# Layer-1 attention's value product grouped by key tile instead of query tile

## The chip, the cores and the metric

The kernel runs on one core of a Trainium2 chip. The metric is the device time in microseconds of one execution. A core has TensorE (the page calls its matmuls PE and its weight loads PEld), VectorE (DVE), ScalarE (ACT), GpSimd (POOL) and the queue engine SP.

## What is computed

Two transformer layers with adaptive layer norm, on x of 4 batches, 512 tokens and 256 channels. Layer 0 has attention with 16 heads of 16 channels that share one key and value head, and a feed-forward part that picks 8 of 64 expert biases. Layer 1 has attention with 16 heads of 128 channels, with an RMS norm on queries and keys, and a gated feed-forward part whose weights are looked up in a table of 16 values. The change concerns layer 1's attention alone, which the reference writes so:

```python
scores = jnp.einsum('bhqd,bhkd->bhqk', q, k) * scale
mask = k_idx > q_idx
scores = jnp.where(mask[None, None], -jnp.inf, scores)
attn = jax.nn.softmax(scores.astype(jnp.float32), axis=-1).astype(q.dtype)
out = jnp.einsum('bhqk,bhkd->bhqd', attn, v)
```

The mask is causal: a query attends only to keys at or before its own place. With 512 tokens in four tiles of 128, query tile t needs key tiles 0 to t, so a head has ten pairs of a query tile and a key tile.

## The kernel before, in words

The kernel is written engine by engine, with semaphores. Each engine has its own list of instructions, whose order is written out by hand, and executes it in that order.

Layer 1's attention goes in 16 rounds: 4 groups of 4 heads, and in each group the 4 batches. A round (the function round1, once for each engine) has two parts.

In the **projection part** TensorE multiplies the normed input by the group's weights, split in a high and a low half (mm3, L278 to L280), into 12 bank tiles. ACT copies them out (L755) to qk and v1. TensorE then does the output projection of the round before (out_proj1, the same lines). DVE takes statistics of queries and keys (L1022), works out the scale and applies it (L1041), adds the round before to x (L1008, L1011), and TensorE turns queries and keys (L1332), which ACT copies to qT and kT (L760).

In the **attention part** a round has 16 items: head h = 0 to 3, and in each head query tile t = 0 to 3. For an item, TensorE multiplies the query tile by key tiles 0 to t (L1342, 128 to 512 columns, float32) and adds the mask (L1343). DVE finds the negative maximum (L1054). ACT takes the exponential and its sum (L776). DVE takes the reciprocal (L1059) and normalizes (L1049). Three items later TensorE turns the probabilities, one 128 x 128 tile after the other (L1353), into bank 5 or 6, and ACT copies the t + 1 turned tiles to pT1 in one activation (L769). pT1 has two buffers, by h % 2.

When the fourth item of a head has been turned, and the first item of the next head behind it, TensorE does the **value product** of the head (L1364). It waits for ACT's last copy (ev1) and for DVE to have read bank 7 after the head before (o1_lo). For each query tile t it adds the key tiles 0 to t: ten products of 128 moving columns, with v1's key tile as the weights, into columns t * 128 to t * 128 + 127 of bank 7. The last one raises pv1. ACT then copies the bank to oH1 (L785), and DVE subtracts that from the bank for the low half oL1 (L1064). After the last head of a round TensorE goes on to the projections of the next round, or at the end of a group to out_proj1.

In pT1 the ten turned tiles of a head lie by query tile: t's tiles start at t (t + 1) / 2 and are next to each other, so ACT's output is one run.

SP loads the next round's normed input (hH, hL) after the projections of a round. POOL builds the feed-forward weights through most of the layer.

Of the kernel before, what the change touches and what calls it, by code (L numbers as in the profile page):

```python
# [24 lines left out]
P = 128  # L25
NB = 4
SEQ = 512
QT = SEQ // P
# [4 lines left out]
HD1 = 128  # L33
# [42 lines left out]
CHAIN = 49  # L76
VW = 32
LAG1 = 3
SCORE_BANKS = (3, 4, 2)


# [47 lines left out]
def build(nc, a, out):  # L129
# [7 lines left out]
    with ExitStack() as top:  # L137
# [7 lines left out]
        def sb(stack, name, shape, dt=F32):  # L145
            return stack.enter_context(nc.sbuf_tensor(name, shape, dt))

        bank = [top.enter_context(nc.psum_tensor(f"bank{i}", [P, 512], F32)) for i in range(8)]
# [82 lines left out]
        s1 = ExitStack()  # L231
# [8 lines left out]
        qT = sb(s1, "qT", [P, HG, SEQ])  # L240
        kT = sb(s1, "kT", [P, HG, SEQ])
        v1 = sb(s1, "v1", [P, QT, HG * HD1])
        pT1 = sb(s1, "pT1", [P, 2, QT * (QT + 1) // 2 * P])
        oH1 = sb(s1, "oH1", [P, HG, SEQ], F32R)
        oL1 = sb(s1, "oL1", [P, HG, SEQ], F32R)

# [359 lines left out]
        def _(act):  # L606
# [142 lines left out]
            def round1(it, norm=False):  # L749
                act.wait_ge(tr_pe, it * 2 * QT)  # L750
                act.wait_ge(pv1, it * HG)
                for u in range(3 * QT):
                    act.wait_ge(p1_pe, it * 3 * QT + u + 1)
                    dst = qk[:, u // 2, u % 2, :] if u < 2 * QT else v1[:, u - 2 * QT, :]
                    act.activation(dst, bank[u % 3][:, :], ACT.Copy).then_inc(p1_act, 1)  # L755
                for u in range(2 * QT):
                    act.wait_ge(tr_pe, it * 2 * QT + u + 1)
                    t = u // 2
                    dst = (qT, kT)[u % 2][:, :, t * P:(t + 1) * P]
                    act.activation(dst, bank[u % 3][:, :].rearrange("p (h t) -> p h t", h=HG), ACT.Copy,  # L760
                                   scale=1.0 if u % 2 else gqk[:, 2:3]).then_inc(tr_act, 1)
                for s in range(ITEMS + LAG1 + 2):
                    i = s - LAG1
                    if 0 <= i < ITEMS:
                        h, t = i // QT, i % QT
                        act.wait_ge(t1_pe, it * ITEMS + i + 1)
                        act.wait_ge(pv1, it * HG + max(h - 1, 0))
                        at = t * (t + 1) // 2 * P
                        act.activation(pT1[:, h % 2, at:at + (t + 1) * P], bank[5 + i % 2][:, 0:(t + 1) * P],  # L769
                                       ACT.Copy).then_inc(ev1, 1)  # L770
                    if s < ITEMS:
                        i = s
                        n = (i % QT + 1) * P
                        act.wait_ge(max1, it * ITEMS + i + 1)
                        act.wait_ge(t1_pe, it * ITEMS + max(i - 3, 0))
                        act.activation(probs[:, i % 4, 0:n], bank[SCORE_BANKS[i % 3]][:, 0:n], ACT.Exp,  # L776
                                       bias=negmax[:, i:i + 1], accum_out=sums[:, i:i + 1]).then_inc(exp1, 1)
                    if norm and s == NORM_PARTS:
                        norm_f1.act_scale(act, 0, 1)
                    i = s - LAG1 - 2  # L780
                    if i >= 0 and i % QT == QT - 1:
                        h = i // QT
                        act.wait_ge(pv1, it * HG + h + 1)
                        act.wait_ge(y1_pe, it * 2)
                        act.activation(oH1[:, h, :], bank[7][:, :], ACT.Copy).then_inc(o1_hi, 1)  # L785
# [328 lines left out]
        def _(pe):  # L1114
# [55 lines left out]
            for j, (l, c) in enumerate(((0, GA), (0, GB), (1, GA), (1, GB))):  # L1170
                for k in range(KT):
                    last = pe.matmul(bank[5][j * VW:(j + 1) * VW, 0:D], sc[:, l, k, :], wmod[:, l, k, c * D:(c + 1) * D],
                                     start=(k == 0), stop=(k == KT - 1))
            last.then_inc(rows_pe, 1)
            for k in range(KT):
                last = pe.matmul(bank[3][VW:2 * VW, :], sc[:, 0, k, :], wmod[:, 0, k, SB * D:(CB + 1) * D],
                                 start=(k == 0), stop=(k == KT - 1))
# [57 lines left out]
            for s in range((NB - 1) * SLOTS0 + AFTER + CHAIN):  # L1235
                for i, b in at(s, TURN, SLOTS0):
# [4 lines left out]
                    if b == i == 0:  # L1241
# [6 lines left out]
                              stop=True).then_inc(st_pe, 1)  # L1248
                for i, b in at(s, 0, SLOTS0):
                    g, (j, h, heads) = i // GU, UNITS[i % GU]  # L1250
                    t = QT - 1 - j
# [10 lines left out]
                    for c in range(heads):  # L1262
                        q = (g * HG + h + c) * SEQ + t * P
                        pe.matmul(to[:, c, :], qst[0:SHIFT, q:q + P], kst[0:SHIFT, b * SEQ:b * SEQ + w],  # L1264
                                  start=(c == 0), stop=False)
                    pe.matmul(to[:, :, t * P:], identb[:, :], maskb[:, :, :].to_broadcast([P, heads, P]), start=False,  # L1266
                              stop=True).then_inc(s0_pe, 1)
                for i, b in at(s, VALUE, SLOTS0):
                    if i % GU in ENDS:
                        g, k = i // GU, ENDS[i % GU]  # L1270
# [5 lines left out]
                        for h in range(HG):  # L1276
                            last = pe.matmul(bank[5][h * VW:(h + 1) * VW, k * P:], vS[:, b * QT + k, :], pT0[k][:, h, :],  # L1277
                                             start=(k == 0), stop=(k == QT - 1))
# [28 lines left out]
            def round1(g, it, first):  # L1307
                pe.wait_ge(w1_lo, g * (3 * KT + HG) + (3 * KT if first else 3 * KT + HG))
                pe.wait_ge(h1_loaded, (it + 1) * 32)
                pe.wait_ge(exp1, it * ITEMS)  # L1310
                for u in range(3 * QT):

                    t, c = (u // 2, u % 2) if u < 2 * QT else (u - 2 * QT, 2)
                    if u >= 3:
                        pe.wait_ge(p1_act, it * 3 * QT + u - 2)
                    else:
                        pe.wait_ge(tr_act, it * 2 * QT)
                    rows = slice(t * P, (t + 1) * P)
                    for k in range(KT):
                        w = c * KT + k  # L1320
                        last = mm3(pe, bank[u % 3][:, :], hH[:, k, rows], hL[:, k, rows], wgH[:, w, :], wgL[:, w, :],
                                   k == 0, k == KT - 1)
                    last.then_inc(p1_pe, 1)
                if not first:
                    out_proj1(it - 1)
                pe.wait_ge(p1_act, (it + 1) * 3 * QT)
                for u in range(2 * QT):
                    pe.wait_ge(qk_norm, it * 2 * QT + u + 1)
                    if u >= 3:
                        pe.wait_ge(tr_act, it * 2 * QT + u - 2)  # L1330
                    for h in range(HG):
                        last = pe.transpose(bank[u % 3][:, h * P:(h + 1) * P],  # L1332
                                            qk[:, u // 2, u % 2, h * HD1:(h + 1) * HD1], identf[:, :])
                    last.then_inc(tr_pe, 1)
                for s in range(ITEMS + LAG1 + 1):
                    if s < ITEMS:
                        i, h, t = s, s // QT, s % QT
                        n = (t + 1) * P
                        if i < QT:
                            pe.wait_ge(tr_act, it * 2 * QT + 2 * (t + 1))  # L1340
                        pe.wait_ge(exp1, it * ITEMS + max(i - 2, 0))
                        pe.matmul(bank[SCORE_BANKS[i % 3]][:, 0:n], qT[:, h, t * P:n], kT[:, h, 0:n], start=True, stop=False)  # L1342
                        pe.matmul(bank[SCORE_BANKS[i % 3]][:, t * P:n], identb[:, :], maskb[:, 0, :], start=False,  # L1343
                                  stop=True).then_inc(s1_pe, 1)
                    i = s - LAG1
                    if 0 <= i < ITEMS:
                        t = i % QT
                        if i == 0:
                            pe.wait_ge(x1_add, it * 2)
                        pe.wait_ge(nrm1, it * ITEMS + i + 1)  # L1350
                        pe.wait_ge(ev1, it * ITEMS + max(i - 1, 0))
                        for k in range(t + 1):
                            last = pe.transpose(bank[5 + i % 2][:, k * P:(k + 1) * P],  # L1353
                                                probs[:, i % 4, k * P:(k + 1) * P], identf[:, :])
                        last.then_inc(t1_pe, 1)
                    i = s - LAG1 - 1
                    if 0 <= i and i % QT == QT - 1:
                        h = i // QT
                        pe.wait_ge(ev1, it * ITEMS + i + 1)
                        pe.wait_ge(o1_lo, it * HG + h)  # L1360
                        for t in range(QT):
                            for k in range(t + 1):
                                at = (t * (t + 1) // 2 + k) * P
                                last = pe.matmul(bank[7][:, t * P:(t + 1) * P], v1[:, k, h * HD1:(h + 1) * HD1],  # L1364
                                                 pT1[:, h % 2, at:at + P], start=(k == 0), stop=(k == t))
                        last.then_inc(pv1, 1)

            def rounds1(g):
# [88 lines left out]
```

## Time and profile before

| | us |
|---|---|
| time, median of 3 runs | 1378.33 |
| lowest and highest of them | 1376.38, 1378.66 |
| the profiled execution's own time | 1382.27 |
| its span | 1380.5 |
| PE busy | 1231.5 (89%) |
| PEld busy | 946.4 (69%) |
| DVE busy | 962.3 (70%) |
| ACT busy | 707.0 (51%) |
| POOL busy | 552.5 (40%) |

The mean granted TensorE clock over the span was 0.942 of full speed. The busy time of a group is the time in which at least one of its records is open; records of TensorE overlap, and their ends are modelled. A matmul in float32 has two records. The chain that ended last is followed back from the last instruction, at each step to what released it. "Idle before" is the time that an engine stood still just ahead of an instruction, with what ended it.

### The profile page before, as it was taken

What the parts mean: (1) busy time and instruction counts of PE and PEld (TensorE: products, weight loads), DVE (VectorE), ACT (ScalarE), POOL (GpSimd) and SP (SyncE); (2) the same over time, 40 slices, a digit from 0 to 9 for tenths busy, and PEclk for the clock granted to TensorE, in tenths of its full rate; (3) what the DMA queues carried; (4) which work ended last, traced back from release to release, by engine and by line L of the source; (5) the groups of instructions that cost most, each with busy time, mean ns of one, the idle gap of its engine ahead of it and who ended that gap; (6) DMA issues with size and microseconds to landing.
All of it is one profiled execution on the core that took longest, in us unless ns stands there. A gap on an engine that the chain in (4) does not pass through costs nothing.

```text
span 1380.5 us, 24347 instructions
## 1 busy us (share of the span) xinstructions
PE 1231.5 (89%) x7708; PEld 946.4 (69%) x7708; DVE 962.3 (70%) x2821; ACT 707.0 (51%) x1639; POOL 552.5 (40%) x509
## 2 busy tenths in 40 slices
PE   6889888886469999999989999999998999999998
PEld 5435454443447787777877877778786788777787
DVE  5766777765467868778778678686677676675553
ACT  3354645455336456465464565554564654645442
POOL 0200000000038988898889888887802200000000
PEclk9799898888579999999999999999999999999999
DMA  6411011001110002101102001012001100000000
GB/s 216 123 30 46 24 43 55 24 32 62 61 55 23 32 11 101 41 0 41 41 10 91 21 27 39 8 38 96 4 30 62 34 32 23 8 0 1 16 16 31
DMA packets 31893, 56.85 MB, mean 41 GB/s; under 512 B 7096, under 2 KB 23328, under 8 KB 31312
## 3 DMA queue, kind: packets, MB, share of 16 engines
q1 hardware_dynamic: 27696, 42.93, 9.3%
q0 software_dynamic: 2976, 8.90, 2.2%
q10 hardware_dynamic: 1152, 4.19, 0.8%
q8 instruction: 31, 0.51, 0.1%
q14 instruction: 38, 0.31, 0.1%
HBM read 44.23 MB, written 11.66 MB: 40 GB/s over the span
## 4 chain that ended last, share of the span: by engine, by line
PE 54%; DVE 29%; issue 9%; ACT 5%; DMA 1%; SPq 1%; DVEq 0%; ACTq 0%
PE bank L1364 11%; PE bank L1342 7%; PE bank L278 6%; PE bank L280 6%; PE bank L279 6%; DVE qkst L1022 5%; DVE qk L1041 4%; PE bank L1353 4%; PE bank L1332 2%; DVE negmax L968 2%; PE bank L1277 2%; PE bank L1246 2%; DVE negmax L1054 2%; ACT hN L326 2%; PE bank L1264 1%
## 5 line engine op out<-in xcount | busy, mean ns | idle before, releaser
L574 POOL TENSOR_SCALAR gtmp<-gidx,lut 128x344 f32<-128x344 int32 (+2 forms) x210 | 302.8, 1442 | 21.3
L577 POOL TENSOR_TENSOR gacc<-gacc,gtmp 128x344 f32<-128x344 f32 (+2 forms) x210 | 183.4, 874 | 17.5
L1342 PE MATMUL bank<-kT,qT 128*128 128x128 f32 (+3 forms) x512 | 179.8, 442 | 9.4 <-ACT probs L776 9.4
L1364 PE MATMUL bank<-pT,v 128*128 128x128 f32 x1280 | 155.5, 277 | 12.3 <-ACT pT L769 12.3
L776 ACT ACTIVATE probs<-bank,negmax 128x128 f32<-128x128 f32 (+3 forms) x256 | 135.6, 530 | 53.6 <-DVE negmax L1054 50.9
L1054 DVE TENSOR_REDUCE negmax<-bank 128x1 f32<-128x128 f32 (+3 forms) x256 | 123.6, 485 | 54.9 <-PE bank L1343 53.5
L1364 PEld LDWEIGHTS bank<-pT,v 128*128 128x128 f32 x1280 | 148.0, 192 | 16.2 <-DVE oL L1064 14.9
L968 DVE TENSOR_REDUCE negmax<-bank 128x1 f32<-128x512 f32 (+3 forms) x176 | 108.9, 636 | 67.5 <-PE bank L1266 66.6
L1022 DVE BATCH_NORM_STATS2 qkst<-qk 128x6 f32<-128x128 f32 x512 | 110.2, 281 | 61.7 <-issue 61.6
L278 PE MATMUL bank<-wgH,hL 128*128 128x512 f32 x384 | 152.9, 398 | 0.2 <-issue 0.2
L280 PE MATMUL bank<-wgH,hH 128*128 128x512 f32 x384 | 153.0, 399 | 0.0
L279 PE MATMUL bank<-wgL,hH 128*128 128x512 f32 x384 | 152.3, 397 | 0.0
L769 ACT ACTIVATE pT<-bank 128x128 f32<-128x128 f32 (+3 forms) x256 | 111.1, 437 | 50.8 <-PE bank L1353 50.7
L567 POOL DMA_DIRECT2D gidx<-in_idx_gate x4 | 2.2, 542 | 336.8 <-DMA h_saved<-wft 336.8
L1049 DVE TENSOR_SCALAR probs<-probs,rsum 128x128 f32<-128x128 f32 (+3 forms) x256 | 123.8, 483 | 7.7
L755 ACT ACTIVATE qk<-bank 128x512 f32<-128x512 f32 x128 | 76.6, 600 | 99.1 <-PE bank L280 99.0
L1353 PE MATMUL bank<-identf,probs 128*128 128x128 f32 x640 | 113.1, 279 | 13.6 <-DVE probs L1049 10.3
L1353 PEld LDWEIGHTS bank<-identf,probs 128*128 128x128 f32 x640 | 69.9, 141 | 62.5 <-DVE probs L1049 29.2
L727 ACT ACTIVATE pT<-bank 128x384 f32<-128x384 f32 (+1 forms) x112 | 58.5, 535 | 84.9 <-PE bank L1247 79.7
L1041 DVE TENSOR_TENSOR qk<-qk,sm 128x512 f32<-128x512 f32 x128 | 97.6, 832 | 0.5
L1064 DVE TENSOR_TENSOR oL<-bank,oH 128x512 fp32r<-128x512 f32 x64 | 44.2, 690 | 76.4 <-ACT oH L785 76.3
L1342 PEld LDWEIGHTS bank<-kT,qT 128*128 128x128 f32 x512 | 77.7, 192 | 16.8 <-ACT probs L776 14.2
(215 smaller groups left out, 2707.2 us busy)
## 6 DMA issues: line engine op xcount, KB each, us to landing
hH<-h_saved SPq DMA_DIRECT2D x16, 512.0 KB, 3.8
hL<-h_saved SPq DMA_DIRECT2D x16, 512.0 KB, 4.8
qst<-q_parts SPq DMA_DIRECT2D x96, 64.0 KB, 2.3
wg<-in_wqkv SPq DMA_DIRECT2D x4, 1536.0 KB, 8.3
gate<-gates POOLq DMA_DIRECT2D x4, 512.0 KB, 7.0
wo<-in_wo SPq DMA_DIRECT2D x4, 512.0 KB, 9.1
out<-x SPq DMA_DIRECT2D x8, 256.0 KB, 2.1
wmod<-in_wmod SPq DMA_DIRECT2D x1, 1536.0 KB, 10.7
```

The costliest lines, as they stand in the source:

```text
L278: pe.matmul(o, wL, mH, start=start, stop=False)
L279: pe.matmul(o, wH, mL, start=False, stop=False)
L280: return pe.matmul(o, wH, mH, start=False, stop=stop)
L574: link(pool.tensor_scalar(tmp if j else acc, part, float(j), lut1[0:rows, j:j + 1], ALU.is_equal, ALU.mult))
L577: link(pool.tensor_tensor(acc, acc, tmp, ALU.add))
L968: dve.tensor_reduce(negmax[:, to:to + (heads - 1) * QT + 1:QT], bank[S_BANKS[(b * SLOTS0 + i) % 3]][:, 0:heads * w].rearrange("p (h k) -> ...
L1022: last = dve.bn_stats(qkst[:, u * HG + h, :], qk[:, u // 2, u % 2, h * HD1:(h + 1) * HD1])
L1041: dve.tensor_tensor(rows, rows, r.to_broadcast([P, HG, HD1]), ALU.mult).then_inc(qk_norm, 1)
L1054: dve.tensor_reduce(negmax[:, i:i + 1], bank[SCORE_BANKS[i % 3]][:, 0:n], AX.X, ALU.max, negate=True).then_inc(max1, 1)
L1342: pe.matmul(bank[SCORE_BANKS[i % 3]][:, 0:n], qT[:, h, t * P:n], kT[:, h, 0:n], start=True, stop=False)
L1353: last = pe.transpose(bank[5 + i % 2][:, k * P:(k + 1) * P], probs[:, i % 4, k * P:(k + 1) * P], identf[:, :])
L1364: last = pe.matmul(bank[7][:, t * P:(t + 1) * P], v1[:, k, h * HD1:(h + 1) * HD1], pT1[:, h % 2, at:at + P], start=(k == 0), stop=(k == t))
```

## The change

pT1 gets a layout by key tile. The turned tile of query tile t and key tile k lies at place t + 3 k instead of t (t + 1) / 2 + k, so the query tiles that need key tile k (k to 3) are next to each other, from place 4 k on. The buffer has 13 places instead of 10, of which three are not used. ACT still does one activation for each item, with an output of t + 1 runs of 128, three tiles apart.

TensorE's value product now has one product for each key tile k: the weights are v1's key tile as before, the moving operand is the turned tiles of query tiles k to 3 (512, 384, 256 and 128 columns), and the output is columns k * 128 to 511 of bank 7. The first product, which covers the whole bank, starts the sum and the other three add to it. The waits and the semaphores are the same.

```diff
--- before.py
+++ after.py
@@ -76,6 +76,8 @@
 CHAIN = 49
 VW = 32
 LAG1 = 3
+PT_STEP = QT - 1
+PT_TILES = PT_STEP * (QT - 1) + QT
 SCORE_BANKS = (3, 4, 2)
 
 
@@ -240,7 +242,7 @@
         qT = sb(s1, "qT", [P, HG, SEQ])
         kT = sb(s1, "kT", [P, HG, SEQ])
         v1 = sb(s1, "v1", [P, QT, HG * HD1])
-        pT1 = sb(s1, "pT1", [P, 2, QT * (QT + 1) // 2 * P])
+        pT1 = sb(s1, "pT1", [P, 2, PT_TILES * P])
         oH1 = sb(s1, "oH1", [P, HG, SEQ], F32R)
         oL1 = sb(s1, "oL1", [P, HG, SEQ], F32R)
 
@@ -765,8 +767,9 @@
                         h, t = i // QT, i % QT
                         act.wait_ge(t1_pe, it * ITEMS + i + 1)
                         act.wait_ge(pv1, it * HG + max(h - 1, 0))
-                        at = t * (t + 1) // 2 * P
-                        act.activation(pT1[:, h % 2, at:at + (t + 1) * P], bank[5 + i % 2][:, 0:(t + 1) * P],
+                        tiles = pT1[:, h % 2, :].rearrange("p (a q) -> p a q", q=P)
+                        act.activation(tiles[:, t:t + PT_STEP * t + 1:PT_STEP, :],
+                                       bank[5 + i % 2][:, 0:(t + 1) * P].rearrange("p (k q) -> p k q", q=P),
                                        ACT.Copy).then_inc(ev1, 1)
                     if s < ITEMS:
                         i = s
@@ -1358,11 +1361,10 @@
                         h = i // QT
                         pe.wait_ge(ev1, it * ITEMS + i + 1)
                         pe.wait_ge(o1_lo, it * HG + h)
-                        for t in range(QT):
-                            for k in range(t + 1):
-                                at = (t * (t + 1) // 2 + k) * P
-                                last = pe.matmul(bank[7][:, t * P:(t + 1) * P], v1[:, k, h * HD1:(h + 1) * HD1],
-                                                 pT1[:, h % 2, at:at + P], start=(k == 0), stop=(k == t))
+                        for k in range(QT):
+                            at = (PT_STEP * k + k) * P
+                            last = pe.matmul(bank[7][:, k * P:], v1[:, k, h * HD1:(h + 1) * HD1],
+                                             pT1[:, h % 2, at:at + (QT - k) * P], start=(k == 0), stop=(k == QT - 1))
                         last.then_inc(pv1, 1)
 
             def rounds1(g):
```

## Rows read from the trace of the kernel before

**Rows 1.** The page, part 1: busy time, share of the span, records.

```profile
PE 1231.5 (89%) x7708; PEld 946.4 (69%) x7708; DVE 962.3 (70%) x2821; ACT 707.0 (51%) x1639; POOL 552.5 (40%) x509
```

**Rows 2.** The page, part 4: the chain that ended last, by engine and line.

```profile
PE 54%; DVE 29%; issue 9%; ACT 5%; DMA 1%; SPq 1%; DVEq 0%; ACTq 0%
PE bank L1364 11%; PE bank L1342 7%; PE bank L278 6%; PE bank L280 6%; PE bank L279 6%; DVE qkst L1022 5%; DVE qk L1041 4%; PE bank L1353 4%; PE bank L1332 2%; DVE negmax L968 2%; PE bank L1277 2%; PE bank L1246 2%; DVE negmax L1054 2%; ACT hN L326 2%; PE bank L1264 1%
```

**Rows 3.** Groups by line and form: busy us, mean ns, idle before.

```profile
L1364 PE MATMUL bank<-pT,v 128*128 128x128 f32 x1280 | 155.5, 277 | 12.3 <-ACT pT L769 12.3
...
L1364 PEld LDWEIGHTS bank<-pT,v 128*128 128x128 f32 x1280 | 148.0, 192 | 16.2 <-DVE oL L1064 14.9 <-ACT pT L769 0.9 <-issue 0.3
```

**Rows 4.** Chain of waits in order of time: start us, us, what.

```profile
427.67 2.30 PE bank L1364 x20
...
541.60 2.23 PE bank L1364 x20
543.83 0.22 PE bank L1342 x2
...
544.34 0.43 PE bank L1342 x2
...
545.16 0.65 PE bank L1342 x2
...
546.31 0.86 PE bank L1342 x2
...
547.34 2.23 PE bank L1364 x20
...
1256.89 2.49 PE bank L1364 x20
```

**Rows 5.** Busy time by engine in one head of the steady part.

```profile
core 0: us, PE busy (x) PEld busy (x) DVE busy (x) ACT busy (x) POOL busy (x), PEclk, DMA share, GB/s
...
541.43:547.17 5.74, 5.74 (x44) 4.66 (x43) 4.64 (x14) 4.16 (x14) 5.37 (x5) 1.00 0.00 0
```

**Rows 6.** Timeline of the same head: start us, us, engine, line.

```profile
544.37 0.39 ACT L769 ACTIVATE pT<-bank 128x256 f32<-128x256 f32 x1 [1.26 <-PE bank L1353]
...
546.34 0.60 ACT L769 ACTIVATE pT<-bank 128x512 f32<-128x512 f32 x1
...
547.06 2.32 PEld L1364 LDWEIGHTS bank<-pT,v 128*128 128x128 f32 x20
...
547.17 2.40 PE L1364 MATMUL bank<-pT,v 128*128 128x128 f32 x20
...
549.41 0.71 PE L1353 MATMUL bank<-identf,probs 128*128 128x128 f32 x5
```

**Rows 7.** The same timeline, last head of the round.

```profile
549.83 0.39 ACT L769 ACTIVATE pT<-bank 128x256 f32<-128x256 f32 x1 [0.93 <-PE bank L1353]
...
550.59 1.03 ACT L769 ACTIVATE pT<-bank 128x384 f32<-128x384 f32 x2
...
551.75 2.49 PE L1364 MATMUL bank<-pT,v 128*128 128x128 f32 x20 [0.76 <-ACT pT L769]
...
554.00 0.48 PE L278 MATMUL bank<-wgH,hL 128*128 128x512 f32 x1
```

**Rows 8.** Groups by line and form: ACT's copies from a bank.

```profile
L760 ACT ACTIVATE qT<-bank,gqk 128x512 f32<-128x512 f32 x64 | 44.8, 700 | 78.9 <-PE bank L1332 78.6
...
L760 ACT ACTIVATE kT<-bank 128x512 f32<-128x512 f32 x64 | 39.2, 612 | 5.3 <-PE bank L1332 5.3
...
L785 ACT ACTIVATE oH<-bank 128x512 fp32r<-128x512 f32 x64 | 38.2, 596 | 42.5 <-PE bank L1364 42.5
L769 ACT ACTIVATE pT<-bank 128x512 f32<-128x512 f32 x64 | 38.1, 596 | 0.5 <-PE bank L1353 0.3
```

## The prediction

> **What bounds the kernel now.** I read the page first, then the chain of waits, then one head of layer-1 attention on the timeline. On the page TensorE is busy for 89% of the span [rows 1], and the chain that ended last runs through it for 54%; the value product L1364 alone holds 11%, the largest share of any line [rows 2]. A record's length is not yet a price: the page says that matmul ends are modelled. The groups by line give L1364 1280 records of 277 ns [rows 3]. There are 64 heads (16 rounds of 4), so 20 records a head: a float32 product is recorded as two. Twenty times 277 ns would be 5.5 us a head, but the group's busy time is 155.5 us, 2.4 a head [rows 3], and on the chain of waits the twenty take 2.23 us [rows 4]. The records overlap, and only the distance from one start to the next is time. The 192 ns of a weight load [rows 3] must be read in the same way: twenty loads lie inside 2.32 us [rows 6].
>
> The chain of waits also says what one product costs at each width, because the score product L1342 is the same kind of operation (float32, 128 weight columns) with 128, 256, 384 and 512 moving columns. Its pairs of records take 0.22, 0.43, 0.65 and 0.86 us [rows 4]. The rise is 0.213 us for each 128 columns, almost exactly proportional: what a product costs beside its columns is a few ns.
>
> In the steady part of a round TensorE is the limit: over one head, 541.43 to 547.17 us, it is busy for 5.74 of 5.74 us at a granted clock of 1.00, that is 2.4 GHz, where DVE has 4.64 and ACT 4.16 [rows 5]. The chain of waits goes from value product to value product through TensorE alone [rows 4]. In the last head of each round it is on the path too: TensorE stands idle 0.76 us for ACT's copies of the turned probabilities, runs the value product, and then goes straight on with the next round's projections [rows 7]. The chain holds such a block for 63 of the 64 heads, from 427.67 to 1256.89 us [rows 4], of 2.23 us in more than half and up to 2.51 where it ends in a hand-over to ACT. So what a value product loses, the kernel loses about 64 times.
>
> **The change part by part.**
>
> *Value product (L1364).* Before: ten products of 128 columns, 1280 columns. After: one each of 512, 384, 256 and 128, again 1280 columns. No arithmetic goes, only twelve of twenty product records and their twelve weight loads. From the pairs of L1342 the new block takes 0.86 + 0.65 + 0.43 + 0.22 = 2.16 us, against 2.23: 0.07 us less a head. Lower bound: fitting one straight line to the four widths leaves about 0.007 us a pair that is not column time, 3.3 ns a record, so twelve records give 0.04 us. Upper bound: start to start the old block is 2.24 us (547.17 to 549.41, the first record of the next transposes [rows 6]); with each pair rounded down by up to 0.005 us the gain is at most 0.10 us. I take 0.07, from rows of exactly these widths: 64 x 0.07 = 4.5 us (bounds 2.6 and 6.4).
>
> The Trainium skill (TensorE: Matmul & The Clock Gate, "Back-to-back issue gap") puts the spacing of lone products at N/2.4 + 2.5 ns, so that the twelve would be worth 12 x 2.5 = 30 ns a head and the whole 1.9 us, an estimate from that page. The row speaks for more: 2.23 us over twenty records is 111.5 ns, 4.8 over the 106.7 ns that 128 columns take by L1342's slope.
>
> *The order of accumulation.* Each key tile now adds into all later query columns of the bank instead of finishing one query tile first. The bank is copied out only after the last product either way (L785 waits for the whole head), so nothing starts earlier or later within the block. The products before follow each other on the same 128 columns at 111.5 ns, so no wait of one accumulation for the other is seen. Cost: nothing; TensorE's own order covers it.
>
> *The eviction of turned probabilities (L769).* The same 256 activations over the same elements, but the output is now up to four runs of 128 with a step of three tiles. No row shows this very store. The nearest is L760's copy into kT, whose output is four runs of 128 with a step: 612 ns, against 596 for L769 at the same 512 elements [rows 8]. The far one is L760 into qT, 700 ns [rows 8], which also scales by a pointer. So between 0 and 104 ns a four-run copy; less than nothing I exclude, since no work goes. I take kT's 16 ns for four runs, and in proportion 12 for three and 8 for two: 36 ns over the copies that end each head.
>
> Where does that lie? In a steady head ACT starts the 256 copy at 544.37 when the transposes release it, and runs without a gap to the end of the 512 copy at 546.94; the value product starts at 547.17 [rows 6]. A copy's end reaches TensorE after about 0.12 us (the 1.03 us copies from 550.59 end at 551.62, the product starts at 551.75 [rows 7]), so the cover is 547.17 - 546.94 - 0.12 = 0.11 us. The 36 ns fit under it: nothing, in three heads of four. If that cover were gone, every ns beyond would be paid in 48 heads. In the last head of a round there is no cover: 256, 384 and 512 copies all lie between the transposes and the product [rows 7]. There 16 x 0.036 = 0.6 us is paid.
>
> *What the freed time meets.* A stall does not appear in its place: while the value product runs ACT idles for 1.26 us [rows 6], and what both engines do after it (the next reduction, the copy of the transposes) waits for TensorE's next instructions, so it moves forward with them. The next round's inputs are loaded by SP as soon as this round's projections end, a whole attention part ahead of their use, and no instruction moves past another on any queue. The projections, the norms and the output projection keep their lengths and start earlier.
>
> *The buffer.* pT1 grows from ten to thirteen tiles a head; three are never touched. This moves addresses behind it, nothing in time.
>
> **Sum.** -4.5 + 0.6 = -3.9 us. The profiled execution took 1382.27 us, its span 1380.5 and 1.8 around it; it stands 0.3% above the median of 1378.33. So 1378.4 against 1382.27, or -0.28%; at the median, 1378.33 - 3.9 = 1374.4 us. A measurement of this kernel can tell about 0.2%, 2.8 us, from no change, so the forecast is only just outside it.
>
> **The rivals.**
>
> 1. *The copies cost more than their cover (slower).* Place: L769's copies between the transposes of the 256 item and the value product. If each of the three costs x more, a steady head loses 3x - 0.11 and gains 0.07, a last head loses 3x and gains 0.07. Break-even: 48 x (3x - 0.18) + 16 x (3x - 0.07) = 0, x = 0.051 us. At qT's price, x = 0.104, it is 48 x 0.132 + 16 x 0.242 = +10 us: 1388.5. For it: the cover is thin, 0.11 us. Against it: the four-run copy whose scale is a constant costs 16 ns more, and L769's own 596 equals other unbroken copies such as L785's [rows 8].
>
> 2. *The overhead is smaller than the pairs say (no change).* If the price of a record is the fitted 3.3 ns, 64 x 0.04 = 2.6 us go, less 0.6 for the copies: -2.0, 1376.3 us, within what can be told. By the 2.5 ns of the Trainium skill (the same section) it would be 1.9 - 0.6 = 1.3 us, 1377.0, an estimate; the trace has more a record. For it: rounding of 0.01 us a pair is as large as what is sought. Against it: 2.23 appears in 33 heads alike, and twenty records at 3.3 would give 2.20.
>
> 3. *The loads were holding up the array (much faster).* If a part of each 192 ns load were in the path, twelve loads fewer would give more than the columns say. At most the 4.8 ns a record could be loads, so the limit is the 0.10 us a head above: -6.4 us, 1372.0. Anything like 12 x 192 ns is excluded, since the whole block lasts 2.23 us and the columns need 2.13 of it.
>
> **How the numbers follow.** Forecast (-2.8 to -5 us) 0.58; rival 1, 0.07; rival 2, 0.30; rival 3, 0.05. Faster by over 0.2% holds the forecast and rival 3: 0.63. Within 0.2% is rival 2: 0.30. Slower is rival 1: 0.07. The three runs spread from 1376.4 to 1378.7, so a median is known to about 1 us. Low end: rival 3's 1372.0 less 1 us, 1371.0. High end: rival 2's 1376.3 and 1 us would be 1377.3; I carry it on to rival 1's break-even, 1378.3, as copies between 16 and 51 ns dearer end there. Left out are rival 1 proper and tails on both sides, under 2 in 10.
>
> **What would show it.** L1364 with 512 records of four widths instead of 1280 of one, its summed records much shorter (354 us before, 1280 x 277 ns) but its busy time only by some 5 us; x8 blocks of about 2.16 us on the chain; a steady head of 5.67 us with TensorE still busy throughout; no idle before L1364 except in last heads; L769's 512 form near 612 ns. An idle in front of L1364 in the steady heads would speak for rival 1; a block of 2.19 us for rival 2; one under 2.13 would prove the column price wrong.

## The result, and the profile after

The changed kernel took 1373.31 us (median of 18 runs) beside 1378.42 us for the kernel before (18 runs): a ratio of 0.9964, with a 95% interval of 0.9951 to 0.9976, or -5.1 us. On two later occasions the same kernel stood at 0.9983 (0.9965 to 1.0, -2.4 us by the medians) and 0.9968 (0.995 to 0.9987, -4.3 us) of before. It is faster, by 2.4 to 5.1 us as measured, though one of the three intervals reaches no change, and the three lie around the 3.9 us forecast.

The page after, parts 1 and 4 (they answer to [rows 1, 2]):

```profile
PE 1227.8 (89%) x6940; PEld 890.8 (65%) x6940; DVE 960.2 (70%) x2821; ACT 706.8 (51%) x1639; POOL 552.7 (40%) x509
...
PE bank L1366 10%; PE bank L1345 7%; PE bank L280 6%; PE bank L281 6%; PE bank L282 6%; DVE qkst L1025 5%; DVE qk L1044 4%; PE bank L1356 4%; PE bank L1335 2%; DVE negmax L971 2%; PE bank L1280 2%; PE bank L1249 2%; ACT hN L328 2%; DVE negmax L1057 1%; PE bank L1267 1%
```

768 records fewer on PE, and as many loads fewer. TensorE's busy time is only 3.7 us lower, that of its loads 55.6 us. The value product is now L1366, the score product L1345, the transposes L1356, the copies L771.

Groups by line and form after (shape, count, busy us, mean ns of one, idle before); they answer to [rows 3, 8]:

```profile
L1366 PEld LDWEIGHTS bank<-pT,v 128*128 128x128 f32 x512 | 92.3, 190 | 67.1 <-issue 30.9 <-DVE oL L1067 14.9 <-ACT pT L771 0.9
...
L1366 PE MATMUL bank<-pT,v 128*128 128x512 f32 x128 | 67.6, 610 | 12.3 <-ACT pT L771 12.1
...
L771 ACT ACTIVATE pT<-bank 128x512 f32<-128x512 f32 x64 | 38.1, 596 | 0.3 <-PE bank L1356 0.2
```

The copies with the stepped output take 596 ns, exactly as before. The forecast had them at 612.

The chain of waits after (start us, us, what), the answer to [rows 4]:

```profile
428.90 2.23 PE bank L1366 x8
...
543.13 2.16 PE bank L1366 x8
545.29 0.22 PE bank L1345 x2
...
545.79 0.43 PE bank L1345 x2
...
546.62 0.65 PE bank L1345 x2
...
547.77 0.86 PE bank L1345 x2
...
548.80 2.16 PE bank L1366 x8
...
1252.79 2.42 PE bank L1366 x8
```

A block of eight records takes 2.16 us, what four pairs of the score product add up to, and the pairs themselves are unchanged. All 64 heads are on the chain, 35 of them at 2.16. From the first block's start to the last one's it is 1252.79 - 428.90 = 823.89 us, against 1256.89 - 427.67 = 829.22 [rows 4]: 5.3 us, so the time was gained there.

Busy time by engine in one steady head after, the answer to [rows 5]:

```profile
core 0: us, PE busy (x) PEld busy (x) DVE busy (x) ACT busy (x) POOL busy (x), PEclk, DMA share, GB/s
543.13:548.80 5.67, 5.67 (x32) 3.79 (x31) 4.64 (x14) 4.17 (x14) 5.30 (x5) 1.00 0.00 0
```

5.67 us a head instead of 5.74, and TensorE is still busy in all of it.

### The profile page after: what moved, and what is told of

It reads as the page before. It is cut to its first block, busy times and chain, and to the rows that moved or that the text cites. A ratio compares the mean times of both kernels' runs of the same rounds, so it can differ in the third digit from the quotient of the medians.

```text
span 1376.3 us, 22811 instructions
## 1 busy us (share of the span) xinstructions
PE 1227.8 (89%) x6940; PEld 890.8 (65%) x6940; DVE 960.2 (70%) x2821; ACT 706.8 (51%) x1639; POOL 552.7 (40%) x509
## 4 chain that ended last, share of the span: by engine, by line
PE 54%; DVE 28%; issue 10%; ACT 5%; DMA 1%; SPq 1%; DVEq 0%; ACTq 0%
PE bank L1366 10%; PE bank L1345 7%; PE bank L280 6%; PE bank L281 6%; PE bank L282 6%; DVE qkst L1025 5%; DVE qk L1044 4%; PE bank L1356 4%; PE bank L1335 2%; DVE negmax L971 2%; PE bank L1280 2%; PE bank L1249 2%; ACT hN L328 2%; DVE negmax L1057 1%; PE bank L1267 1%
## 5 line engine op out<-in xcount | busy, mean ns | idle before, releaser
L579 POOL TENSOR_TENSOR gacc<-gacc,gtmp 128x344 f32<-128x344 f32 (+2 forms) x210 | 183.4, 874 | 17.5
L1345 PE MATMUL bank<-kT,qT 128*128 128x128 f32 (+3 forms) x512 | 181.3, 445 | 9.3 <-ACT probs L779 9.3
L1366 PE MATMUL bank<-pT,v 128*128 128x512 f32 (+3 forms) x512 | 150.7, 437 | 12.3 <-ACT pT L771 12.1
L771 ACT ACTIVATE pT<-bank 128x128 f32<-128x128 f32 (+3 forms) x256 | 110.9, 437 | 48.7 <-PE bank L1356 48.6
L1366 PEld LDWEIGHTS bank<-pT,v 128*128 128x128 f32 x512 | 92.3, 190 | 67.1 <-issue 30.9
L1052 DVE TENSOR_SCALAR probs<-probs,rsum 128x128 f32<-128x128 f32 (+3 forms) x256 | 120.9, 472 | 7.7
L1356 PE MATMUL bank<-identf,probs 128*128 128x128 f32 x640 | 113.0, 279 | 12.8 <-DVE probs L1052 9.7
L1356 PEld LDWEIGHTS bank<-identf,probs 128*128 128x128 f32 x640 | 70.2, 142 | 61.5 <-issue 29.4
L1345 PEld LDWEIGHTS bank<-kT,qT 128*128 128x128 f32 x512 | 78.3, 193 | 16.9 <-ACT probs L779 14.4
```

The lines of the kernel that those rows point to most:

```text
L579: link(pool.tensor_tensor(acc, acc, tmp, ALU.add))
L1356: last = pe.transpose(bank[5 + i % 2][:, k * P:(k + 1) * P], probs[:, i % 4, k * P:(k + 1) * P], identf[:, :])
L1366: last = pe.matmul(bank[7][:, k * P:], v1[:, k, h * HD1:(h + 1) * HD1], pT1[:, h % 2, at:at + (QT - k) * P], start=(k == 0), stop=(k == QT ...
```

## The experiments

**Layout alone.** pT1 and the copies as in the change, the old ten products:

```diff
-                        for k in range(QT):
-                            at = (PT_STEP * k + k) * P
-                            last = pe.matmul(bank[7][:, k * P:], ...)
+                        for t in range(QT):
+                            for k in range(t + 1):
+                                at = (t + PT_STEP * k) * P
+                                last = pe.matmul(bank[7][:, t * P:(t + 1) * P], ...)
```

> Only the layout of pT1 and ACT's stepped copies are those of the change; the value product is the old one, ten products of 128 columns by query tile. If the gain lies in the number of products alone: x20 blocks of 2.23 us, copies of 596 ns as in the changed kernel, and the time of before, 1378 us within 2 us. If the layout itself gave something (or if the copies' step costs): 1373 to 1376 us, or over 1380.

Measured: 1.0006 of before (0.9988 to 1.0024). Its chain has the block of before, and its copies the length that both kernels have:

```profile
542.11 2.23 PE bank L1367 x20
```

```profile
L771 ACT ACTIVATE pT<-bank 128x512 f32<-128x512 f32 x64 | 38.2, 596 | 0.5 <-PE bank L1356 0.3
```

So the layout gives and costs nothing that can be measured, and the block and the copies are unchanged; the gain is in the products.

**Seven products**, twice. Key tile 0 in one product, the others in products of 128:

```diff
-                            last = pe.matmul(bank[7][:, k * P:], ...)
+                            width = QT if k == 0 else 1
+                            for j in range(0, QT - k, width):
+                                last = pe.matmul(bank[7][:, (k + j) * P:(k + j + width) * P], ...)
```

> Key tile 0 in one product of 512 columns, the other key tiles in six products of 128: seven products, 14 records a head, and key-tile order. If each record of 128 columns costs a fixed 4.8 ns beside its columns: block 0.86 + 12 x 0.1115 = 2.20 us, half of the gain, -2.2 us, 1376 us. If only very long products gain, or if the order of accumulation is what gains: block 2.16 or 2.23 us and 1373 or 1378 us.

> Seven products again, for the size: 2.20 us a block on the chain, 0.035 us less a head than before, -2.2 us, ratio 0.9984. If shorter blocks bring no time unless all products are long: 1.000.

Measured: 1.0007 (0.9987 to 1.0028) and 0.9998 (0.998 to 1.0016). The block is what was expected; in the chain of waits of the first of the two:

```profile
543.59 2.20 PE bank L1368 x14
```

The time is not: the intervals hold no change, and the expected 0.9984 lies just outside the one and inside the other. What the first round loses, below, can account for most of it.

**Half-width products.** The kernel before, each product cut in two of 64 columns:

```diff
-                                last = pe.matmul(bank[7][:, t * P:(t + 1) * P], ..., pT1[:, h % 2, at:at + P], ...)
+                            for half in range(2):
+                                last = pe.matmul(bank[7][:, to:to + 64], ..., pT1[:, h % 2, at:at + 64], ...)
```

(the halves of a query tile each run through its key tiles, with `to` and `at` moved by 64).

> The kernel before with every product cut in two halves of 64 columns: 40 records a head over the same columns. If a record costs its columns and a fixed 4.8 ns: block 2.133 + 40 x 0.0048 = 2.33 us, +6 us, 1384 us. If what the records of 128 columns run at, 111.5 ns, is the pace of the weight loads, a record of 64 columns runs no faster: block 40 x 0.1115 = 4.46 us, 2.2 us more in each of 64 heads, +143 us, 1521 us.

Measured: 1543.9 us, 1.1192 of before. The chain of waits:

```profile
494.19 4.41 PE bank L1366 x40
```

4.41 / 40 = 110.3 ns a record, for half the columns. A record of 64 columns is no faster than one of 128, so what a record of 128 runs at, 111.5 ns, is not its columns and a fixed extra. The trace of the kernel before has two rows that say what it is. An early step of layer 0 multiplies 16 columns at a time, each record with a load of 128 columns, and the value product of layer 0 has float32 records of 128 columns with loads of 32 (timeline):

```profile
25.10 0.26 PE L278 MATMUL bank<-w0H,wft 128*128 128x16 f32 x1
25.21 0.26 PE L279 MATMUL bank<-w0L,wf 128*128 128x16 f32 x1
...
91.22 0.43 PE L1277 MATMUL bank<-pT,vS 128*32 128x128 f32 x8
```

With loads of 128 columns even records of 16 start 0.11 us apart. With loads of 32 eight records are over in 0.36 us (the next matmul starts at 91.57), 45 ns each (these products, each into 32 partitions of its bank, take less time for a column too). So it is not the issue of a record with its load that takes 0.11 us: it is the pace at which float32 loads of 128 columns follow each other. The Trainium skill (TensorE: Matmul & The Clock Gate, "LDWEIGHTS (loading the stationary operand)") puts a load at its columns over 1.2, for 128 columns an estimate of 106.7 ns; the trace comes close to that, with 110 to 112. Columns and loads happen to need almost the same time at 128 columns, which is why both pictures fitted the rows of before. From 256 columns on the load is hidden, and the pair costs its columns.

The whole time missed its expectation of 1521 us by 23. The blocks give 64 x 2.18 = 140 of the 166 us. Of the rest, 9 us are two stops of TensorE that the kernel with three blocks, below, has too; and eight rounds of this profile had a granted clock of 0.89 to 0.97, against three in the kernel before.

**Copies made dearer.** First all four of a head, then only the first one; one1 is a column of ones.

```diff
-                                       ACT.Copy).then_inc(ev1, 1)
+                                       ACT.Copy, scale=one1[:, 0:1]).then_inc(ev1, 1)
```

> The changed kernel with L771's copies made dearer: a scale by a pointer to a column of ones, which by qT's row is about 0.1 us a copy. If the cover of the copies is the 0.11 us read from the steady head: 48 heads pay 0.30 - 0.11 = 0.19, 16 pay 0.30, +14 us over the changed kernel, 1387 us, and TensorE idle ahead of the value product in steady heads. If the cover is thicker than read (TensorE's order does not wait there): only the last heads pay, +5 us, 1378 us. If the copies also delay the exponentials behind them: over +20 us.

Measured: 1389.6 us, 1.0081 of before (1.0054 to 1.0108), +12 us on before and so 13 to 16 on the changed kernel. The copies' groups, and the timeline of two steady heads:

```profile
L774 ACT ACTIVATE pT<-bank,one 128x512 f32<-128x512 f32 x64 | 44.8, 701 | 0.2
L774 ACT ACTIVATE pT<-bank,one 128x384 f32<-128x384 f32 x64 | 37.6, 588 | 0.0
L774 ACT ACTIVATE pT<-bank,one 128x256 f32<-128x256 f32 x64 | 30.2, 472 | 54.6 <-PE bank L1359 54.6
```

```profile
541.92 0.30 PEld L1369 LDWEIGHTS bank<-pT,v 128*128 128x128 f32 x2 [0.16 <-issue]
541.92 2.42 PE L1369 MATMUL bank<-pT,v 128*128 128x512 f32 x8
...
547.82 0.30 PEld L1369 LDWEIGHTS bank<-pT,v 128*128 128x128 f32 x2 [0.16 <-issue]
547.83 2.42 PE L1369 MATMUL bank<-pT,v 128*128 128x512 f32 x8
```

The three copies ahead of the product are longer by 0.105, 0.089 and 0.090 us, 0.28 in sum, and the head by 547.83 - 541.92 - 5.67 = 0.24. With a cover of 0.11 it would have been 0.17. There is hardly any cover: what waits for the copy is the block's first weight load. ACT's first and last copy ahead of the second of these products:

```profile
544.88 0.47 ACT L774 ACTIVATE pT<-bank,one 128x256 f32<-128x256 f32 x1 [1.34 <-PE bank L1359]
...
546.99 0.71 ACT L774 ACTIVATE pT<-bank,one 128x512 f32<-128x512 f32 x1
```

From the start of the 256 copy to the end of the 512 copy it is 2.82 us, against 2.57 before [rows 6]; the load starts 0.12 after the copy's end in both, so it moved by the whole 0.25. In the kernel before that load starts at 547.06, 0.11 ahead of its matmul [rows 6], which is just when the news of the copy's end at 546.94 can be there. When the copies are late, the records of load and matmul start together, and the 0.1 us by which the load used to run ahead is lost as well.

```diff
-                                       ACT.Copy).then_inc(ev1, 1)
+                                       ACT.Copy, scale=one1[:, 0:1] if t == 0 else 1.0).then_inc(ev1, 1)
```

> The changed kernel with only the first copy of each head (128 elements, the one behind which no value product waits soon) made dearer by 0.09 us. If it is the chain of the 256, 384 and 512 copies ahead of the value product that has no cover: nothing, 1373 to 1376 us, heads of 5.67 us. If ACT's work as such is the limit: +0.09 x 64 = +6 us over the changed kernel, and heads of 5.76 us.

Measured: 1375.4 us, 0.998 of before (0.9961 to 1.0). The first copy is longer by 0.09 us, and the next two blocks on the chain start 5.66 us apart, as in the changed kernel:

```profile
L774 ACT ACTIVATE pT<-bank,one 128x128 f32<-128x128 f32 x64 | 23.1, 361 | 0.1
```

```profile
539.99 2.16 PE bank L1369 x8
...
545.65 2.16 PE bank L1369 x8
```

So it is the place of the work, not its sum on ACT. The product's own time hides the first copy; the other three stand right ahead of the load.

**A step of four tiles.** PT_STEP is 4, so the copies' runs are 2048 bytes apart, as kT's are:

```diff
-PT_STEP = QT - 1
+PT_STEP = QT
```

> The changed kernel with a step of four tiles (2048 bytes) between the runs of the copies instead of three. If kT's 612 ns came from its step of 2048 bytes: L771's copies of 512 elements near 612 ns, last heads 0.04 us later, 1374 us. If a step costs nothing at all: 596 ns and the time of the changed kernel, 1373 us.

Measured: 0.9976 of before (0.9957 to 0.9994), with the group

```profile
L771 ACT ACTIVATE pT<-bank 128x512 f32<-128x512 f32 x64 | 38.1, 595 | 0.8 <-PE bank L1356 0.7
```

A step costs nothing here. kT's copies in the changed kernel spread far more than a fixed price would (minimum, median and maximum ns):

```profile
L762 ACT ACTIVATE kT<-bank x64: 589/607/648, 416.7 to 1227.2; 128x512 f32<-128x512 f32 x64
```

The fastest of them is below 596. What lengthens the others was not tried.

**The changed kernel again**, twice.

> The changed kernel again, on the same chip and beside the same runs of before as the others: 4 to 6 us below before by either theory, blocks of 2.16 us.

> The changed kernel a third time, on another occasion, for the size: its blocks save 0.07 to 0.08 us in 64 heads, -4.5 to -5 us, ratio 0.9964 to 0.9967. If the whole were rather what the second comparison read (0.9983), blocks would have to give back 2 us somewhere; then 0.9975 to 0.999 again.

Measured: 0.9983 (0.9965 to 1.0) and 0.9968 (0.995 to 0.9987); the blocks are 2.16 us in both. The first, -2.4 us, missed its expectation of 4 to 6 us; the second, -4.3, comes just short of its own. From the first block to the last they took 823.89 and 824.25 us, against 823.89 in the first profile of the change, and 829.22 and 827.54 in the two profiles with the old blocks: the gain there is 3.3 to 5.3 us.

**Three blocks in place of one**, with the new products and with the old:

```diff
+                        for again in range(3):
                             for k in range(QT):
```

> The changed kernel with each head's value product done three times into the same bank (the last one counts). Every block is on the path, so +2 x 2.16 x 64 = +276 us over the changed kernel, 1650 us.

> The kernel before with each head's value product done three times. +2 x 2.235 x 64 = +286 us over before, 1664 us. The difference to the changed kernel's three blocks is three times the gain of one: 13 to 15 us if a block gains 0.07 to 0.08 us, 8 us if 0.04, 6 us if 0.03.

Measured: 1643.8 us (1.1914 of before; 1650 expected) and 1669.5 (1.209; 1664 expected). Three blocks on the chain, new and then old:

```profile
508.09 6.47 PE bank L1367 x24
```

```profile
510.06 6.70 PE bank L1365 x60
```

The difference is 0.23 us a head, 0.077 a block, and 64 x 0.23 = 14.7 us in all. The kernels differ by 25.7. The other 11 are not in the blocks; some 9 of them are two stops. With 30 old products in a head, TensorE stands still for 4.8 and 4.9 us at two of the three changes of group, at the first projection after its outer loop begins anew. The timeline around one of the two:

```profile
678.67 4.71 DVE L959 TENSOR_TENSOR wgL<-wg,wgH 128x512 fp32r<-128x512 f32 x6
...
688.36 0.19 PEld L278 LDWEIGHTS bank<-wgH,hL 128*128 128x128 f32 x1 [4.83 <-issue]
688.36 0.50 PE L278 MATMUL bank<-wgH,hL 128*128 128x512 f32 x1 [4.62 <-DVE woL L959]
```

The load's row puts the stop down to no releaser, the matmul's to DVE's woL. In the code TensorE waits at this place for the six wgL and not for woL, and they were done at 678.67 + 4.71 = 683.38. So something else holds it for the 5 us after that. The DMA queues from 678 to 690 us of the same profile show what moved then:

```profile
q8 instruction: 3, 0.05, 1.8%
```

Three packets of instructions, 0.05 MB, were moved in the 3 us ahead of this stop and in it, and three around the other. The half-width kernel, with 80 products in a round, has stops of 4.8 and 4.4 us at the same two places, with two such packets at each. With the new products three times (48 in a round) there are neither stops nor such packets at these places, and the longest wait there is 0.9 us, for DVE's wgL. Over the whole span the queue moved 58 packets with three old blocks and 52 with half-width products, against 32 with three new blocks and 31 in the kernel before. So the stops go with instructions being loaded; a run that shortens TensorE's code alone was not made.

**Only the first key tile.** The value product leaves out key tiles 1 to 3, to see what would bound a head next:

```diff
-                        for k in range(QT):
-                            ...
+                        last = pe.matmul(bank[7][:, :], v1[:, 0, ...], pT1[:, h % 2, 0:SEQ], start=True, stop=True)
```

> The value product leaves out key tiles 1 to 3: one product of 512 columns, 2 records a head, 0.86 us instead of 2.16. If TensorE still sets the pace of a head with so short a block: heads of 5.67 - 1.30 = 4.37 us, -83 us, 1290 us. If DVE (busy 4.64 us a head) or the chain of reduction, exponential and transposes takes over: heads of 4.7 to 5.4 us, 1305 to 1350 us, with idle ahead of L1345 or L1356.

Measured: 1314.5 us, 59 below the 1373.3 of the changed kernel where the full saving would have been 83. In the timeline of a steady head TensorE now waits for the normalized probabilities, and the busy time by engine (columns as above) shows who is behind it:

```profile
536.36 0.55 PE L1356 MATMUL bank<-identf,probs 128*128 128x128 f32 x3 [0.39 <-DVE probs L1052]
```

```profile
533.86:538.93 5.07, 4.68 (x26) 2.87 (x25) 4.96 (x15) 4.20 (x14) 3.28 (x4) 1.00 0.21 59
```

The head takes 5.07 us, with DVE busy for 4.96. By this head, a saving on TensorE counts down to about 0.6 us below today's 5.67, and no further; the step between was not tried.

**Where part of the gain went: the first round.** No kernel was made for this; it is read from the profiles, above all from nine: two with the old blocks (before, layout alone), two of seven products, and five with the new blocks (the changed kernel three times, the step of four, the dearer first copy). In the round from the first head of the layer to the first head of the next round, the changed kernel is slower than before, 55.29 us against 482.17 - 427.67 = 54.50 on the chain of waits, where a later round gains its 0.3 (51.29 against 51.63). All seven profiles with shorter blocks (four, or seven products) have this first round, of 55.27 to 55.42 us; the two with the old blocks have 54.36 and 54.50. Together with the 0.3 that its four blocks save, it costs about 1.2 us of the gain. Two things make it up.

The first, about 0.7 us, is DVE's part. Before the scores can be reduced, DVE works out the scale of queries and keys in a chain of small operations, applies it, and adds the round before to x. The chain's start, the scaling and the first reduction on DVE's timeline, before and then after:

```profile
459.05 0.22 DVE L1028 TENSOR_TENSOR sm<-qkst 128x32 f32<-128x32 f32 x1
...
465.23 6.63 DVE L1041 TENSOR_TENSOR qk<-qk,sm 128x512 f32<-128x512 f32 x8
...
475.43 0.62 DVE L1054 TENSOR_REDUCE negmax<-bank 128x1 f32<-128x128 f32 x2
```

```profile
459.85 0.22 DVE L1031 TENSOR_TENSOR sm<-qkst 128x32 f32<-128x32 f32 x1
460.11 0.93 DVE L1032 TENSOR_TENSOR sm<-qkst 128x32 f32<-128x32 f32 x1
...
466.45 6.88 DVE L1044 TENSOR_TENSOR qk<-qk,sm 128x512 f32<-128x512 f32 x8
...
476.88 0.62 DVE L1057 TENSOR_REDUCE negmax<-bank 128x1 f32<-128x128 f32 x2
```

```profile
460.03 0.93 POOL L579 TENSOR_TENSOR gacc<-gacc,gtmp 128x344 f32<-128x344 f32 x1
```

After, the chain starts 0.43 us earlier in the round (30.95 us after the first block instead of 31.38), but its reduction comes 17.03 us later instead of 16.38. Most small operations take about 0.2 us; those that took 0.8 to 1.0 each lie over one of POOL's additions (L579 after, L577 before), as the last row shows, and end 0.03 to 0.08 us behind it, in every profile of these nine. Two of them fall into the chain in both profiles with the old blocks, three in all seven with shorter blocks. In this profile the scaling takes 0.25 us more as well. That POOL holds them up is read from these rows, not tested.

The second, about 0.55 us, is the clock. TensorE waits for this work at the start of the attention part, 1.80 us before against 2.10 after:

```profile
476.26 1.12 PE L1342 MATMUL bank<-kT,qT 128*128 128x512 f32 x2 [1.80 <-ACT probs L776]
```

```profile
477.72 1.78 PE L1345 MATMUL bank<-kT,qT 128*128 128x512 f32 x2 [2.10 <-ACT probs L779]
```

Busy time and granted clock from there to the next value product, before and after, and the same stretch of the fifth round in the second profile of the changed kernel; then the first round and a later one after:

```profile
476.26:482.17 5.91, 5.18 (x28) 3.18 (x29) 5.46 (x18) 4.76 (x16) 5.44 (x6) 1.00 0.01 3
477.72:484.19 6.47, 6.47 (x27) 3.99 (x28) 5.61 (x18) 4.70 (x15) 6.00 (x6) 0.74 0.00 0
697.26:703.20 5.94, 5.22 (x27) 3.21 (x28) 5.50 (x18) 4.80 (x16) 5.47 (x6) 1.00 0.00 0
...
428.90:484.19 55.29, 52.03 (x273) 38.90 (x273) 41.63 (x122) 28.88 (x73) 49.18 (x41) 0.97 0.08 26
...
967.57:1018.86 51.29, 50.12 (x274) 38.00 (x273) 36.14 (x123) 28.38 (x74) 25.80 (x28) 1.00 0.07 23
```

A granted clock of 0.74 means that part of the 6.47 us ran at the lower level, 1.2 GHz; with the old blocks it is 1.00 and 5.9 us. In all seven profiles with shorter blocks the wait is 2.10 us and the clock 0.74. The new products alone do not bring this: with the dearer copies, where the products are the same and the wait is 1.66 us, this stretch has 1.00 and 5.90 us, and the whole round 54.71. Nor does a wait of 2.10 us alone: the fifth round above has the same wait at 697.26 us, and its clock stays at 1.00. That round still loses to before, 54.78 us against 54.42: the same DVE chain with three long operations. Why the clock falls in the first round stays open.

A loss of about 1.2 us would account for the seven products, whose 2.2 us shrink to one, within what their intervals allow. Another dip of the clock, at the last change of group, was there before and after, and the same kernel had it in different lengths: that stretch took 59.82 us in one profile of the changed kernel and 57.86 in another, against 60.26 and 59.23 with the old blocks.

## Why the prediction came out as it did

- *TensorE bounds the steady head and the block is on the path in every head.* Right: 64 blocks on the chain, heads 0.07 us shorter, TensorE still fully busy.
- *Value product, 2.23 to 2.16 us, -4.5 us.* Right to the hundredth, and the three-block kernels give 0.077 a block, 4.9 us. The pairs of the score product were the right price: they carry their own loads with them.
- *What the price is made of.* Wrong. The sum took a record's cost as columns and a few fixed ns, and rival 3 (the loads hold up the array) as unlikely. The half-width kernel, with the rows of 16 columns, shows that records of 128 columns run at the pace of their loads. The bound that rival 3 was given, 0.10 us a head, still held, since the loads' pace and the columns' nearly coincide at 128. Rival 2's fitted 3.3 ns is what the eight records of the new block cost beside their columns, (2.16 - 2.133) / 8, but not the twenty of the old one (4.8).
- *The weighing of 2.5 ns a product*, from the Trainium skill (TensorE: Matmul & The Clock Gate, "Back-to-back issue gap"), came to 1.9 us. The blocks gained 4.9: the row was the better guide.
- *The copies, +0.6 us.* Mis-sized: it measured 0. The mean of kT's copies, 612 ns, was taken for the price of a step, but their fastest is quicker than an unbroken copy, and the same step in pT1 cost nothing.
- *The cover of 0.11 us.* Misread. The product's start was taken for what waits, but its load is, 0.11 earlier. The change did no harm only because the copies stayed as they were, which was luck: at the 16 ns that the sum gave them, with no cover, they would have cost all 64 heads 0.036 us, by estimate 2.3 us in all and not 0.6, and rival 1's break-even would have come at about 0.024 us a copy, not 0.051.
- *The freed time meets nothing.* Right in the steady heads, wrong in the first round, which loses about 1.2 us: 0.7 where DVE's chain meets POOL's work in another place, and 0.55 where TensorE's clock falls. The step named neither POOL nor the clock.
- *Sum.* -3.9 us against -5.1, -2.4 and -4.3. By the traces the blocks give 4.9 and the first round takes back 1.2, so about -3.7 us. That the forecast comes so close is partly luck: it put 0.4 too little on the blocks, charged 0.6 for copies that cost nothing, and left out the first round's 1.2, and these nearly cancel. The three measurements spread too far to check the last tenths.

## What to carry to other kernels

Price a merged product by rows of the same kind that already have its width, start to start, and not by its records' lengths: here 277 ns records cost 111.5. Float32 products of 128 columns ran at the pace of their weight loads, so cutting them finer cost in full (64 columns: twice the time), and joining them paid only the few ns by which the load is longer than the columns. When a wait's cover is read from a timeline, measure it to the weight load of the waiting product, not to its matmul.

## What the runs showed of the hardware that was not expected

A saving on TensorE need not shorten a stretch that waits for other engines. The first round grew by 0.8 to 1.1 us though each of its blocks had become shorter, in seven profiles of seven. DVE's small operations of about 0.2 us took 0.8 to 1.0 us where they lay over an addition of POOL's, and the granted clock after TensorE's wait was 0.74 instead of 1.00. The same wait of 2.10 us elsewhere left it at 1.00, so the cause of the fall is not settled.

A longer body of TensorE's outer loop (80 or 120 value products a round, written out) came with stops of 4.4 to 4.9 us at two of three changes of group, and with two or three packets of the profile's instruction queue at each; with 48 there was none of either, and the longest wait there was 0.9 us.
